# Moving two elementwise jobs to VectorE and re-spacing the side work of a recurrence kernel

**Profile.** How to read it: one execution, slowest core, us unless ns; L and a number is a source line. 1 busy time by engine, 2 the same in 40 slices (tenths; PEclk the granted TensorE clock), 3 DMA queues, 4 the chain that set the end, 5 groups by cost and what they waited for, 6 DMA issues and landing times.

```text
span 4057.6 us, 187769 instructions; the slowest of 8 cores (4045.5 to 4057.6 us)
## 1 busy us (share of the span) xinstructions
PE 3801.8 (94%) x77672; PEld 2332.4 (57%) x77672; DVE 3030.2 (75%) x16639; ACT 1426.3 (35%) x2376; POOL 833.6 (21%) x1266
## 2 busy tenths in 40 slices
PE   5788889999999999999999999999999999999996
PEld 3456556556565656555565656565655656565654
DVE  5897777777777777777777777777777777777750
ACT  3443765242331415152523314151525233030313
POOL 2231432031212212030312122120303121201121
PEclk8999999999999999999999999999999999999998
DMA  8774881413233223324142332233241423322335
GB/s 252 253 226 128 250 213 33 119 63 114 80 97 105 78 84 98 100 81 117 63 115 80 99 104 78 83 99 99 81 118 63 115 68 99 93 81 80 93 119 161
DMA packets 231664, 454.74 MB, mean 112 GB/s; under 512 B 60136, under 2 KB 60352, under 8 KB 227696
## 3 DMA queue, kind: packets, MB, share of 16 engines
q1 hardware_dynamic: 229088, 434.34, 35.6%
q0 software_dynamic: 1728, 8.39, 0.7%
HBM read 408.60 MB, written 33.55 MB: 109 GB/s over the span
## 4 chain that ended last, share of the span: by engine, by line
PE 77%; DVE 11%; ACT 4%; issue 3%; ACTq 2%; DMA 1%; POOL 1%; POOLq 0%; DVEq 0%; SPq 0%
PE ps_sc L1168 44%; PE ps_f L1287 12%; PE ps_p L1314 12%; DVE s_tp L658 4%; PE ps_p L1245 4%; DVE uv_st L660 3%; ACT actT L938 2%; DVE gjunk L613 2%; PE ps_f L1294 1%; PE ps_f L1249 1%; ACTq L886 1%; ACTq L895 1%; DVE uv_st L668 1%; DVE s_tp L666 1%; DMA x<-wmod 1%
## 5 line engine op out<-in xcount | busy, mean ns | idle before, releaser
L1168 PE MATMUL ps_sc<-wrT,uv_st 128*2 128x256 bf16 x65504 | 2152.7, 273 | 131.1 <-DVE uv_st L660 103.6
L1168 PEld LDWEIGHTS ps_sc<-wrT,uv_st 128*2 128x2 bf16 x65504 | 1374.0, 84 | 929.4 <-DVE uv_st L660 735.1
L658 DVE STREAM_TRANSPOSE s_tp<-ps_sc 128x160 f32<-128x160 f32 x2047 | 715.4, 349 | 573.8 <-PE ps_sc L1168 572.6
L1287 PE MATMUL ps_f<-actT,wring 128*128 128x256 bf16 x4096 | 598.4, 275 | 0.4 <-DMA wring<-wqfc_h 0.4
L660 DVE TENSOR_TENSOR_SCAN uv_st<-s_tp,s_cst 128x10 bf16<-128x10 f32 x4094 | 541.1, 173 | 70.3
L988 ACT ACTIVATE h<-ps_f,bfc_fm,vecs 128x256 bf16<-128x256 f32 x512 | 289.3, 565 | 850.7 <-PE ps_f L1294 850.5
L668 DVE TENSOR_TENSOR_SCAN uv_st<-s_tp,s_cst 128x6 bf16<-128x6 f32 x4094 | 506.4, 165 | 69.7
L666 DVE STREAM_TRANSPOSE s_tp<-ps_sc 128x96 f32<-128x96 f32 x2047 | 545.2, 266 | 0.0
L1314 PE MATMUL ps_p<-wring,h 128*128 128x512 bf16 x2048 | 533.0, 382 | 2.3 <-DMA wring<-wqpr_h 2.3
L1287 PEld LDWEIGHTS ps_f<-actT,wring 128*128 128x128 bf16 x4096 | 361.0, 98 | 162.4 <-issue 125.0
L652 DVE TENSOR_TENSOR ps_sc<-uv_st,ps_sc 128x32 f32<-128x32 bf16 x2047 | 398.5, 195 | 65.5
(11 more groups left out here) (197 smaller groups left out, 2494.4 us busy)
## 6 DMA issues: line engine op xcount, KB each, us to landing
wring<-wqfc_h SPq DMA_DIRECT2D x512, 256.0 KB, 2.8
wring<-wqpr_h SPq DMA_DIRECT2D x512, 256.0 KB, 2.7
h<-W_fc SPq DMA_DIRECT2D x44, 512.0 KB, 5.7
h<-W_proj SPq DMA_DIRECT2D x42, 512.0 KB, 5.0
x<-wmod SPq DMA_DIRECT2D x18, 1024.0 KB, 8.8
xg<-x SPq DMA_DIRECT2D x32, 512.0 KB, 5.9
x<-x SPq DMA_DIRECT2D x32, 512.0 KB, 6.5
out<-x SPq DMA_DIRECT2D x32, 512.0 KB, 3.0
```

Source lines behind the costliest of these rows:

```text
L658: ve.transpose(s_tp[:, 16:16 + 32 * KA], ps_sc[:, o:o + 32 * KA])._wait_ge(s_mm, t).then_inc(s_tr, 1)
L1168: mm = te.matmul(ps_sc[32 * j:32 * j + 2, o:o + 256], uv_st[:, yk:yk + 17:16], wrT[:, k * D + 256 * j:k * D + 256 * (j + 1)], start=(k == ...
L1287: te.matmul(o, wring[:, (n % NR) * D + k * 128:(n % NR) * D + (k + 1) * 128], actT[:, k * 256:(k + 1) * 256], start=(k == 0), stop=False, ...
```

**Starting point.**

- runs of before: 4057.67, 4252.55, 4401.21 us (median 4252.55)
- the profiled execution: 4059.09 us, its span 4057.6 us (cores 4045.5 to 4057.6)
- granted clock by core: 0.989 to 0.993
- TensorE busy: 3801.8 us (94%)
- VectorE busy: 3030.2 us (75%)
- ScalarE busy: 1426.3 us (35%)
- GpSimd busy: 833.6 us (21%)
- chain of waits: TensorE 77%, VectorE 11%, ScalarE 4% of the span

**Task.**

```python
mod = (silu(c) @ wmod).reshape(16, 6, 1, 1024)         # sa, ca, ga, sb, cb, gb
h = layernorm(x) * (1 + ca) + sa
z = sigmoid(einsum('bld,ed->ble', h, Wg) + bg)
# recurrence over 2048 time steps, state s of shape [16, 1024], starts at 0
s = df * s + (1 - df) * (z_t * (h_t - (s @ Wr.T + br)))   # df = sigmoid(decay)
x = x + ga * (layernorm(all s) * ln_w + ln_b) @ Wo.T + bo ...   # ga scales Wo's product and bo
h = layernorm(x) * (1 + cb) + sb
# feed-forward 1024 -> 4096 -> 1024 with fake-quantised weights and rank-16 additions
x = x + gb * ffn(h)
```

**Modification.** VectorE takes the subtraction h-br (`hm_vector`, at eight positions) from ScalarE, and two of the four 512-column attention additions from GpSimd (`att_add`, with a semaphore of its own). The gate's 64 products go into twelve consecutive positions (17 to 28) in place of sixteen between 17 and 33. The second norm, the feed-forward and the projection begin four positions earlier, and the projection's products are spread over 41 positions in place of 37.

```diff
-Z_AT = (17, 19, 21, 23, 25, 27, 30, 32)
+Z_AT, ZN = 17, 12
-LN2_AT, T2_AT, LF_AT, FC_AT = (25, 29), 36, 40, 41
+LN2_AT, T2_AT, LF_AT, FC_AT = (25, 26), 32, 36, 37
-PR_AT, PRN, LP_AT = 83, 37, 86
+PR_AT, PRN, LP_AT = 79, 41, 82
 HM = 5
+HM_AT = (17, 18, 19, 20, 21, 28, 30, 32)
+    ZE_AT = tuple(Z_AT + (8 * e + 7) * ZN // 64 + 1 for e in range(KC))
...
     def uv_gpsimd(gp, c, e, b):
         gp.wait_ge(s_u, n + 1)
+        gp.wait_ge(s_hm, n + 1)
...
-    def att_gpsimd(gp, c, i, h):
+    def att_add(en, c, i, h, sem):
...
-        gp.wait_ge(s_att, 4 * c + i + 1)
-        gp.wait_ge(s_xa, 4 * c + i + 1)
-        op = gp.tensor_tensor(x1[:, xs], x1[:, xs], tmpo[:, ...], op=ALU.add)
+        en.wait_ge(s_att, 4 * c + i + 1)
+        en.wait_ge(s_xa, 4 * c + i + 1)
+        op = en.tensor_tensor(x1[:, xs], x1[:, xs], tmpo[:, ...], op=ALU.add)
         if h:
-            op.then_inc(s_wev, 1)
+            op.then_inc(sem, 1)
...
                 q = po - ATT_AT - 1
-                if 0 <= q < 8 and 0 <= c < NCH:
+                if 0 <= q < 4 and 0 <= c < NCH:
                     pace_gpsimd(gp, first(w) + po)
-                    att_gpsimd(gp, c, q // 2, q % 2)
-                q = po - ATT_AT - 9
+                    att_add(gp, c, q // 2, q % 2, s_wev)
+                q = po - ATT_AT - 5
                 if 0 <= q < 16 and w + 1 < NCH:
                     uv_gpsimd(gp, w + 1, q // 2, q % 2)
...
+    def hm_vector(ve, n):
+        e = n % 8
+        ve.wait_ge(s_ge, 2 * (n // 8) + 2)
+        if n >= HM:
+            ve.wait_ge(s_uv, n - HM + 1)
+        ve.tensor_scalar(hmp[:, (n % HM) * 256:(n % HM + 1) * 256], actG[:, e * 256:(e + 1) * 256],
+                         vecs[:, NBR + e:NBR + e + 1], None, op0=ALU.add).then_inc(s_hm, 1)
...
                     step_vector(ve, t)
+                if w + 1 < NCH and po in HM_AT:
+                    hm_vector(ve, 8 * (w + 1) + HM_AT.index(po))
...
+                q = po - ATT_AT - 2
+                if 0 <= q < 4:
+                    att_add(ve, c, 2 + q // 2, q % 2, s_wed)
...
     def gate_z_scalar(sc, c, e):
-        if n >= HM:
-            sc.wait_ge(s_uv, n - HM + 1)
-        sc.activation(hmp[:, (n % HM) * 256:(n % HM + 1) * 256], actG[:, e * 256:(e + 1) * 256], AF.Identity,
-                      bias=vecs[:, NBR + e:NBR + e + 1])
         sc.drain().then_inc(s_u, 1)
...
     def ln2_sums_scalar(sc, c, b):
-        sc.wait_ge(s_wev, 4 * c + 2 * b + 2)
+        sc.wait_ge(s_wed if b else s_wev, 2 * c + 2)
...
-                if w + 1 < NCH and po - 1 in Z_AT:
-                    gate_z_scalar(sc, w + 1, Z_AT.index(po - 1))
+                if w + 1 < NCH and po in ZE_AT:
+                    gate_z_scalar(sc, w + 1, ZE_AT.index(po))
-                if po == LN2_AT[1] + 3:
+                if po == LN2_AT[1] + 4:
                     for b in range(NB):
                         ln2_norm_scalar(sc, c, b)
...
-                    if po in ZS:
-                        e, h = ZS.index(po) // 2, ZS.index(po) % 2
-                        gate_z_tensor(te, w + 1, e, range(4 * h, 4 * h + 4))
+                    if Z_AT <= po < Z_AT + ZN:
+                        gate_z_tensor(te, w + 1, [m for m in range(64) if m * ZN // 64 == po - Z_AT])
```

More of the change, by code:

```diff
@@ L155, in build_program @@
     s_gs, s_gm, s_gn, s_gt, s_ge = S("s_gs"), S("s_gm"), S("s_gn"), S("s_gt"), S("s_ge")
-    s_zmm, s_zev, s_u, s_uv = S("s_zmm"), S("s_zev"), S("s_u"), S("s_uv")
+    s_zmm, s_zev, s_u, s_hm, s_uv = S("s_zmm"), S("s_zev"), S("s_u"), S("s_hm"), S("s_uv")
     s_qml = [S(f"s_qml{i}") for i in range(4)]
@@ L178, in build_program @@
         S("s_xa"), S("s_wo"), S("s_gr"), S("s_ys"), S("s_ym"), S("s_att"), S("s_wev"))
+    s_wed = S("s_wed")
     s_as, s_am, s_an, s_xb, s_at, s_ae = (
@@ L183, in build_program @@
         S("s_fmm"), S("s_gelu"), S("s_pmm"), S("s_pl"), S("s_pev"), S("s_om"), S("s_oa"), S("s_out"))
-    ZS = [z + h for z in Z_AT for h in range(2)]
+    ZE_AT = tuple(Z_AT + (8 * e + 7) * ZN // 64 + 1 for e in range(KC))
     rowv = lambda d: d.ap().rearrange("(k p) -> k p", p=128)
@@ L468, in x_bias2_gpsimd @@
             op.then_inc(s_xb, 1)
-    def att_gpsimd(gp, c, i, h):
+    def att_add(en, c, i, h, sem):
         b, xs, bs = quarter(c, i, h)
-        gp.wait_ge(s_att, 4 * c + i + 1)
-        gp.wait_ge(s_xa, 4 * c + i + 1)
-        op = gp.tensor_tensor(x1[:, xs], x1[:, xs], tmpo[:, i * 512 + h * 256:i * 512 + (h + 1) * 256], op=ALU.add)
+        en.wait_ge(s_att, 4 * c + i + 1)
+        en.wait_ge(s_xa, 4 * c + i + 1)
+        op = en.tensor_tensor(x1[:, xs], x1[:, xs], tmpo[:, i * 512 + h * 256:i * 512 + (h + 1) * 256], op=ALU.add)
         if h:
-            op.then_inc(s_wev, 1)
+            op.then_inc(sem, 1)
     def out_scale_gpsimd(gp, c, i, h):
@@ L678, in u_vector @@
         uv3 = uv_st[:, 0:UV].rearrange("p (t x) -> p x t", x=32)
[L679 to L682, removed]
+        hm_vector(ve, e)
         ve.wait_ge(s_zev, e + 1)
@@ L865, in gate_evac_scalar @@
             sc.wait_ge(s_zmm, KC * c)
+            sc.wait_ge(s_hm, KC * c)
         if c == 1 and b == 0:
@@ L954, in out_scalar @@
         sc.wait_ge(s_pl, c + 1)
-        sc.wait_ge(s_wev, 4 * (c + 1))
+        sc.wait_ge(s_wev, 2 * (c + 1))
+        sc.wait_ge(s_wed, 2 * (c + 1))
         sc.activation(tmpo[:, i * 512:(i + 1) * 512], ps_p[:, i * 512:(i + 1) * 512], AF.Identity,
@@ L1191, in gate_tr_tensor, with gate_z_tensor @@
                 tr.then_inc(s_gt, 1)
[L1193 to L1196, removed]
+    def gate_z_tensor(te, c, ms):
+        for m in ms:
+            e, k = m // 8, m % 8
+            n = 8 * c + e
+            if m == 0:
                 te.wait_ge(s_ge, 2 * c + 2)
-            if e == 1 and c > LAG:
+            if m == 8 and c > LAG:
                 te.wait_ge(s_ys, 2 * (c - LAG))
-            if n >= 2:
+            if k == 0 and n >= 2:
                 te.wait_ge(s_zev, n - 1)
-        for k in ks:
             mm = te.matmul(ps_f[:, (e % 2) * 512:(e % 2) * 512 + 256],
@@ L1312, in proj_tensor @@
         if a == 0:
-            te.wait_ge(s_wev, 4 * (c + 1))
+            te.wait_ge(s_wev, 2 * (c + 1))
+            te.wait_ge(s_wed, 2 * (c + 1))
         mm = te.matmul(ps_p[:, (2 * b + hh) * 512:(2 * b + hh + 1) * 512],
@@ L1437, in setup_tensor @@
             else:
-                gate_z_tensor(te, 0, int(u[1]), range(KC))
+                gate_z_tensor(te, 0, range(8 * int(u[1]), 8 * int(u[1]) + 8))
     def side_tensor(te, po):
@@ L1454, in unit_at @@
     def unit_at(w, po):
-        gate = w + 1 < NCH and (po in TG_AT or po in ZS)
+        gate = w + 1 < NCH and (po in TG_AT or Z_AT <= po < Z_AT + ZN)
         rest = w >= LAG and (WO_AT <= po < WO_AT + 16 or po in (T2_AT, T2_AT + 1, LF_AT)
```

**Outcome.** Change in run time: +0.79%.

| | before | after |
|---|---|---|
| median of 5 runs | 4252.55 us | 4095.36 us |
| lowest | 4057.67 us | 4086.38 us |
| profiled execution, its span | 4059.09, 4057.6 us | 4086.38, 4084.8 us |
| start of the last recurrence step | 3928.5 us | 3957.7 us |
| ratio after to before, 95% interval | | 1.0079 [1.0064, 1.0094] |

The kernel became 0.8% slower.

A forecast was written before the change was run, and what follows sets the result against it. A ring between TensorE and VectorE bounds the kernel; 5.2 us added less 1.1 and 1.8 is 2.3 us a block, 30 us over 13 blocks, less 5 us from the last three: 4059 + 25, say 4085 us, range 4035 to 4260.

The forecast's parts named there:

- The ring's base times: TensorE and VectorE alternating in every step: 1.79 us lightly filled, 1.95 us with four projection products; 12 fewer such steps save 1.8 us.
- Where TensorE would wait: Fourth gate tile at position 21, waiting about 2.1 us for the second sigmoid; transposes at 32 and last gate tile, 0.7 us.
- VectorE's twelve operations: Added where a step has 0.23 us to spare, estimated 0.3 to 0.4 us each: about 0.1 us each, 1.2 us a block.
- about 1.1 us of stalls a block: Stalls of the chain before the change, around the attention and the second norm, claimed to disappear: about 1.1 us a block.
- The subtraction at position 30: VectorE's subtraction waits for a GpSimd product standing behind the second norm's statistics, which follow ScalarE: 1.2 us a block.
- 2.1 + 1.2 + 1.2 + 0.7 = 5.2: Added us a block: fourth gate tile's wait, VectorE's twelve operations, subtraction at position 30, transposes with last gate tile.
- The class: Verdict for the whole kernel: no change by the 2% bound, 0.80; faster by over 2% 0.03, slower 0.17.
- 4059 + 25 us: Whole kernel: 30 us lost over 13 blocks, less 5 us from the last three blocks, added to 4059: say 4085 us.
- The strongest way to the other side: GpSimd's adds and products hold up VectorE's new operations, twelve times 0.5 us more a block: about 4165 us; slower had 0.17.

**Why the prediction was right in its number and wrong in its reasons.**

The main cause of the measured 1.0079 [1.0064, 1.0094], 30 us, is ScalarE's single queue between positions 17 and 32 of a block: the change moved up what waits for that queue by more than it shortened the queue. The queue's run up to the second norm became 1.8 us shorter. The gate products that need the banks emptied by its sigmoids moved up by as much as five positions, 9.0 us, and had 4.9 us of room; the norm's transposes moved up by four positions, 7.2 us, and had 1.6 us of room. In a block the stretch from position 17 to 41 went from 0.95 to 5.28 us over its unhindered time. By the runs, the gate in twelve steps cost 2.6 us of this and the earlier norm and feed-forward 2.0 us, while VectorE's work alone gave back 0.25 us (0.95 to 0.70). Against it stand the 2.0 us that the re-spaced projection gained.

- **The ring's base times.** The prediction took 1.79 us for an unhindered step and 1.95 us for a projection step with four products, and 12 such steps fewer a block, 1.8 us. The traces have 24 such steps a block before and 12 after, 1.8 us, so mechanism and size were right. The stretch of 79 to 119 shows 2.0 us, 3.78 against 1.78, as 0.2 us of feed-forward steps moved out of it to positions 38 to 41.
- **Where TensorE would wait.** It named the fourth gate tile behind the sigmoid behind the attention evictions, at 2.1 us (its own moments, 1981.6 and 1984.0 us, give 2.4), and the transposes with the last gate tile, at 0.7 us. The waits of the two tiles are in the trace, at 1.44 and 1.15 us. The first is smaller because the sigmoid ended 0.4 us earlier in the block (9.9 us after the start of position 17 in place of 10.3) and TensorE came later. It put at nothing a third, 0.51 us of TensorE waiting for the statistics of the attention output at position 18, as the second gate tile now begins one step earlier.
- **VectorE's twelve operations.** Priced at about 0.1 us each, 1.2 us a block. This term was mis-sized: with VectorE's new work alone the kernel took 1.0001 of before [0.9988, 1.0014], and its steps from 17 to 31, where eleven of the twelve stand, were together 0.28 us over the unhindered time, against 0.29 before. An added subtraction, listed at 0.34 us, moves the next operation by 0.14 us and disappears in the 0.23 us of slack. On the other side stood about 1.1 us of stalls a block that were said to go; 0.95 us over the unhindered time were there, the larger part where VectorE's scans ran beside GpSimd additions and products that started in the middle of a step (a pair of 0.24 us took 0.61, one of 0.26 us took 0.75).
- **The subtraction at position 30.** Priced at 1.2 us, measured at 1.84 us over in positions 30 and 31; the path, ScalarE's sums, GpSimd's statistics, GpSimd's product, was the one named.
- **The step that failed** is the sum "2.1 + 1.2 + 1.2 + 0.7 = 5.2", in two ways. Its 1.2 us for VectorE's operations were at most about 0.3 us. And it sized the other waits each by itself, where they are one delay of ScalarE's queue met at several customers: 0.51, 1.44 and 1.15 us of TensorE and 1.84 us at positions 30 and 31, 4.9 us in place of 2.1 + 0.7 + 1.2 = 4.0. With the second sigmoid moved ahead of the attention evictions the wait of 1.44 us shrank to two of 0.2, the next grew to 1.92 us, and the kernel took 1.0094 of before [1.0075, 1.0114]. With the waiting subtraction moved from position 30 to 34 that wait went and the kernel took 1.0079 [1.0061, 1.0096], 1.98 us now standing ahead of the norm's transposes. With the norm's sums cut to half their columns, 1.7 us less for ScalarE, the block became 1.8 us shorter and two runs took 4063.58 and 4064.91 us. That the 5.2 came near the 5.28 measured is luck, two errors in balance: about 0.9 us too much for VectorE, and 0.9 us too little for the waits.
- **The class.** From its own sum, 4059 + 25 us, the prediction had a loss of 0.6%, and called it no change by the 2% bound. Compared with the 4059 us that it added to, it was a forecast of a slightly slower kernel, and 0.8% was measured, with an interval that lies clear of 1; set against the tabulated median of 4252.55 us the same 4085 us reads as a gain of 4%, which there wasn't. This last step, from the sum to the verdict, failed as well: the text should have said slower, and against what.
- **The strongest way to the other side**, GpSimd holding up VectorE's new operations for 4165 us, didn't happen. The Trainium skill's page "GPSIMD Engine Reference" (1. Specifications) says that GpSimd shares its SBUF interfaces with VectorE and that they contend where VectorE reads two SBUF inputs or runs in a 2-port mode. The scans read two SBUF inputs, and in the kernel before a pair of them took 0.61 us in place of 0.24 beside a GpSimd product, which agrees. In one block of the changed kernel the one subtraction that ran beside a GpSimd product took 0.60 us in place of 0.34; it reads one SBUF tensor, and no run here shows in which mode it ran. The eleven others of that block, most of which start just ahead of GpSimd's paced operations, took 0.34 to 0.42 us.

Why ScalarE's queue became so little shorter can be read in its cycle. With the subtraction a gate tile took it 2.50 us (sigmoids at 1986.07 and 1988.57 us), without it 2.31 us (2226.61 and 2228.92): the subtraction was listed at 0.70 us, but ran under the tail of the 1.53 us that the write of the gated value takes. What was taken off the engine was not what its queue was spending time on.

**What to carry to other kernels.**

Before moving work off an engine or moving its customers earlier, add up that engine's unbroken run of work in its own queue and compare the end of that run with the moment when each customer wants its result (1.6 and 4.9 us of room here, with customers moved by 7.2 and 9.0); a mean busy share (35% here) says nothing about it. Several waits with one releaser engine behind them are usually one delay: size them together, from the end of the engine's run, and test by removing one: if the engine is the limit, the wait moves on to the next customer. An operation taken off a queue is worth the change of the interval between repeats, not its listed duration: 0.19 us here for one listed at 0.70.

**What the runs showed of the hardware.**

- ScalarE's eviction of 256 columns per partition took 0.47 us for the sigmoid with a contiguous f32 result, and 1.53 us for the scaling whose 256 bf16 results go to every 32nd element of `uv_st`; the GpSimd product with the same kind of target took 0.77 us for 128. The Trainium skill's page "ScalarE: Activation LUTs" (What ACT_TABLE_LOAD costs) gives about 280 ns and 0.833 ns per element, 0.49 us for 256: the contiguous case agrees, the strided one took three times as long. No run here changed the stride alone, so that it is the stride stays an inference.
- Back-to-back VectorE operations overlap: a 128x256 subtraction listed at 0.34 us delayed the next operation by 0.14 us, and beside a GpSimd product one was listed at 0.60 us.
- VectorE's scans, which read two SBUF operands, were stretched where a GpSimd operation ran beside them: in the kernel before, next to a burst of four products (2.48 us from 2004.43),

```profile
2004.45 0.61 DVE L668 TENSOR_TENSOR_SCAN uv_st<-s_tp,s_cst 128x6 bf16<-128x6 f32 x2
...
2006.06 0.56 DVE L660 TENSOR_TENSOR_SCAN uv_st<-s_tp,s_cst 128x10 bf16<-128x10 f32 x2
```

  against 0.24 and 0.26 us for the same pairs in quiet steps. Where GpSimd's operation started right behind the last scan of a step (the additions from 1983.41 us on, one a step), the steps of positions 22 to 31 took 1.80 us on average.
- TensorE's granted clock fell to the lower of its two levels behind a wait of about 2 us in some steps and not in others. With the second sigmoid moved ahead, in one block, it was 0.99 in the 9 us up to the end of a second wait (of 1.92 and 1.97 us, ended at 2015.27 and 2024.09) and 0.50 in the 3 us behind it, and 32 products of 256 columns took 1.88 us in place of 1.05. In a block of the changed kernel, after waits of 1.15 and 1.97 us that lay as far apart, it stayed at 1.00. In the kernel with the last subtractions later it was 0.50 behind the wait ahead of the norm's transposes in blocks 5 and 11, and the stretch took 6.51 and 6.25 us there, against 4.98 to 5.27 in the others from 3 to 14.
